# Last layer of a four-layer network: fewer weights sent early, GpSimd places a group, a new order in the tile loop, and VectorE adds two tiles

## The diff under test

SyncE sends three tiles' weights early and the others once all batches are placed. GpSimd places the group before the last one. In the tile loop ScalarE's `hidden_hi` goes behind the next tile's cast and the result of two tiles before, and VectorE's `hidden_lo` goes behind `x3_lo_part`. VectorE, not GpSimd, adds tiles 21 and 22 into `residual`, one after the other.

```diff
+EARLY3 = 3
...
             for t in range(T3):
+                if t == EARLY3:
+                    sp.wait_ge(placed, NG - 1)
+                    sp.wait_ge(placed_pool, 1)
+                    sp.wait_ge(last_placed, 1)
                 if t >= BUFS3:
                     sp.wait_ge(e_out, finished(t - BUFS3))
                 sp.dma_start(wq[:, t % BUFS3, :].bitcast(F32),
...
+            n = NG - 2
+            pool.wait_ge(slots3, 1)
+            _, slots = nc.values_load_multi_w_load_instructions(
+                slot3[0:1, n * G:(n + 1) * G], engines=POOL, min_val=0, max_val=SL3 - 1,
+                skip_runtime_bounds_check_because="the table holds slots")
+            pool.wait_ge(x3_fill, 32)
+            pool.wait_ge(q_x3, n + 1)
+            for j in range(G):
+                last = pool.tensor_copy(x3s[:, bass.ds(slots[j], 1), :].rearrange("p a s -> p (a s)"), res[:, n * G + j, :])
+            last.then_inc(placed_pool, 1)
...
-            with pool.Fori(0, T3 // 2) as i:
+            with pool.Fori(0, (T3 - 2) // 2) as i:
                 for par in range(2):
                     add3(2 * i + par, par)
             if T3 % 2:
-                add3(T3 - 1, 0)
+                add3(T3 - 3, 0)
...
-                if g >= 3:
+                if g >= 3 and g - 3 < NG - 2:
                     place(g - 3)
             place(NG - 1)
...
             def tile3(t, j, result=True, more=True):
                 silu(t, j % 2, j % BUFS3)
-                hi3(t, j % 2)
                 if more:
                     act.wait_ge(e_in, 2 * t + 2)
                     x3_hi_part(t + 3, j % 3)
                 if result:
                     result3(t - 2, j % 2, (j - 2) % BUFS3)
+                hi3(t, j % 2)
...
             def tile3(t, j, more=True):
                 mul3(t, j % 2, j % BUFS3)
-                lo3(t, j % 2)
                 if more:
                     x3_lo_part(t + 3, j % 3)
+                lo3(t, j % 2)
...
+            for t in range(T3 - 2, T3):
+                _, rows = nc.values_load_multi_w_load_instructions(
+                    batch3[0:1, TB3 * t:TB3 * (t + 1)], engines=DVE, min_val=0, max_val=BP - 1,
+                    skip_runtime_bounds_check_because="the table holds batches and empty ones")
+                dve.wait_ge(e_out, finished(t))
+                if t == T3 - 2:
+                    dve.wait_ge(e_add, T3 - 2 + CREDIT)
+                else:
+                    dve.wait_ge(last_add, 1)
+                for q in range(TB3):
+                    row = res[:, bass.ds(rows[q], 1), :].rearrange("p a s -> p (a s)")
+                    last = dve.tensor_tensor(row, row, zs3[:, t % 2, q, :], ALU.add)
+                last.then_inc(last_add, 1)
...
-            pe.wait_ge(e_add, T3 + CREDIT)
+            pe.wait_ge(last_add, 2)
```

More of the change, by code:

```diff
@@ L307, in build @@
         q_mm, q_tok, q_turn, q_x3 = (sem("l2_" + n) for n in ("mm", "tok", "turn", "x3"))
-        x3_fill, placed, last_placed = sem("x3_slots_filled"), sem("x3_placed"), sem("x3_last_placed")
+        x3_fill, placed, placed_pool, last_placed = (
+            sem("x3_" + n) for n in ("slots_filled", "placed_act", "placed_pool", "last_placed"))
         ld_q = [sem(f"ld_tile_weights3_{i}") for i in range(BUFS3)]
@@ L312, in build @@
             sem("l3_" + n) for n in ("x_hi", "x_lo", "in", "silu", "mul", "hi", "lo", "down", "out", "add"))
+        last_add = sem("l3_last_added")
         y_turn, y_act, y_dve, stored = sem("out_turned"), sem("out_even"), sem("out_odd"), sem("out_stored")
@@ L489, in _ @@
                     pool.tensor_tensor(hsl[:, n % 2, :], hs[:, :], hsh[:, n % 2, :].bitcast(F32), ALU.subtract).then_inc(l_hsl, 1)
+            n = NG - 2
[8 more added lines that the diff above has]
+            last.then_inc(placed_pool, 1)
             pool.wait_ge(batches3, 1)
             pool.wait_ge(q_x3, NG)
-            pool.wait_ge(placed, NG)
+            pool.wait_ge(placed, NG - 1)
             pool.wait_ge(last_placed, 1)
@@ L686, in tile3 @@
                     result3(t - 2, j % 2, (j - 2) % BUFS3)
+                hi3(t, j % 2)
             act.wait_ge(last_placed, 1)
-            act.wait_ge(placed, NG)
+            act.wait_ge(placed_pool, 1)
+            act.wait_ge(placed, NG - 1)
             for t in range(3):
```

## The program it belongs to

```python
x = x + _L2_cond_ref(x, cond_8, ...)          # third layer
# fourth layer, _L3_cond_ref:
expert = jnp.argmax(opcode_onehot, axis=-1)   # one expert for each batch
wu, bu = (W_up[expert], b_up[expert])         # wg, bg and wd, bd in the same way
up = jnp.einsum('bsd,bhd->bsh', x, wu) + bu[:, None, :]
gate = jnp.einsum('bsd,bhd->bsh', x, wg) + bg[:, None, :]
hidden = jax.nn.silu(up) * gate
out = jnp.einsum('bsh,bdh->bsd', hidden, wd) + bd[:, None, :]
x = x + out
```

## Baseline

| | |
|---|---|
| time, median of 3 | 436.77 us (436.69 to 438.51) |
| profiled execution | 438.11 us, its span 436.4 us |
| TensorE matmul busy | 385.1 us (88%) |
| VectorE busy | 300.3 us (69%) |
| ScalarE busy | 243.7 us (56%) |
| GpSimd busy | 239.2 us (55%) |
| first matmul of the last layer | at 359.56 us |
| first of the output turns | at 426.72 us |

### Its profile

One profiled execution on the slowest core, in us unless ns is written; L12 is line 12 of the kernel. 1 busy time (PEld: TensorE's weight loads), 2 busy tenths in 40 slices (PEclk: granted clock), 3 DMA queues, 4 the chain that ended last, 5 costly groups with the idle time before them and its releaser, 6 DMA issues.

```text
span 436.4 us, 9420 instructions
## 1 busy us (share of the span) xinstructions
PE 385.1 (88%) x2287; PEld 321.9 (74%) x2289; DVE 300.3 (69%) x587; ACT 243.7 (56%) x607; POOL 239.2 (55%) x917
## 2 busy tenths in 40 slices
PE   7788877998988999999999999999899939998955
PEld 3566655766976778888889999997577619888845
DVE  3587777772777777777777767767867625777732
ACT  5555555742433445555555555555856375777742
POOL 1553463423475675757576686774486100666681
PEclk9699999999999999999999999999999977999997
DMA  7807787639456689898857667650600820777705
GB/s 265 346 9 259 268 327 230 280 152 401 171 191 239 250 272 300 308 242 267 273 196 271 214 234 280 229 205 2 240 38 2 353 84 2 308 307 315 300 1 192
DMA packets 17763, 96.27 MB, mean 221 GB/s; under 512 B 5186, under 2 KB 5738, under 8 KB 12906
## 3 DMA queue, kind: packets, MB, share of 16 engines
q1 hardware_dynamic: 17738, 95.98, 60.6%
HBM read 62.36 MB, written 15.47 MB: 178 GB/s over the span
## 4 chain that ended last, share of the span: by engine, by line
DVE 34%; issue 19%; ACT 18%; PE 16%; POOL 6%; POOLq 3%; DMA 1%; DVEq 1%; SPq 1%; ACTq 0%
DVE ps L879 14%; PE ps L1159 11%; ACT hidden_hi L564 10%; POOL residual L506 5%; DVE ps L864 4%; ACT hidden_hi L545 3%; DVE hidden_lo L883 3%; DVE hidden_lo L868 3%; ACT gelu_out L559 2%; DVE w_hi_lo L955 2%; PE ps L1335 2%; POOLq L498 1%; ACT w_bot L628 1%; PE ps L1429 1%; DMA b<-in_b_layer 1%
## 5 line engine op out<-in xcount | busy, mean ns | idle before, releaser
L1159 PE MATMUL ps<-tile_x,expert_weights 128*128 128x384 f32 x672 | 148.6, 345 | 10.4 <-DVE hidden_lo L883 8.0
L1159 PEld LDWEIGHTS ps<-tile_x,expert_weights 128*128 128x128 f32 x672 | 113.8, 188 | 28.7 <-DVE hidden_lo L883 23.5
L460 POOL TENSOR_TENSOR residual<-residual,tile_out 128x32 f32 x336 | 76.0, 264 | 62.3 <-DVE tile_out L889 62.3
L564 ACT CAST hidden_hi<-ps 128x384 fp32r<-128x384 f32 x112 | 53.8, 480 | 94.5 <-DVE ps L879 91.3
L883 DVE TENSOR_TENSOR hidden_lo<-ps,hidden_hi 128x384 fp32r<-128x384 f32 x112 | 62.5, 558 | 48.4 <-ACT hidden_hi L564 46.0
L1159 PE MATMUL ps<-hidden_hi,expert_weights 128*128 128x384 f32 x224 | 75.5, 337 | 1.0 <-DVE hidden_lo L883 1.0
L450 POOL CAST tile_x<-x_hi_lo 128x64 fp32r x336 | 63.0, 239 | 18.2 <-issue 18.1
L879 DVE TENSOR_TENSOR ps<-gelu_out,ps 128x384 f32<-128x384 f32 x112 | 62.4, 557 | 8.4 <-ACT gelu_out L559 6.6
L1159 PE MATMUL ps<-x_hi_lo,shared_weights 128*128 (+1 forms) x192 | 57.3, 427 | 12.3 <-DVE hidden_lo L868 10.6
L506 POOL TENSOR_TENSOR residual<-residual,tile_out 128x32 f32 x184 | 39.6, 252 | 45.1 <-ACT tile_out L675 30.6
L559 ACT ACTIVATE gelu_out<-ps 128x384 f32<-128x384 f32 x112 | 55.7, 498 | 6.8 <-PE ps L1159 6.8
(11 more groups left out here) (161 smaller groups left out, 534.4 us busy)
## 6 DMA issues: line engine op xcount, KB each, us to landing
expert_weights<-expert_weights_split SPq DMA_DIRECT2D x28, 1536.0 KB, 6.6
tile_weights<-w_hi_lo SPq DMA_DIRECT2D x23, 770.5 KB, 3.6
expert_weights_split<-expert_weights SPq DMA_DIRECT2D x8, 1536.0 KB, 8.8
weight_stage<-in_w_layer SPq DMA_DIRECT2D x8, 768.0 KB, 5.7
w_hi_lo<-in_w_layer SPq DMA_DIRECT2D x8, 384.0 KB, 7.6
x_raw<-in_x_feature SPq DMA_DIRECT2D x4, 512.0 KB, 6.3
x_slots<-in_x_feature SPq DMA_DIRECT2D x1, 2048.0 KB, 7.6
out<-out_rows SPq DMA_DIRECT2D x8, 256.0 KB, 2.2
```

Source lines behind the costliest of these rows:

```text
L460: last = pool.tensor_tensor(row, row, zs[:, par, q, :], ALU.add)
L564: act.copy(hh[:, c, 0:NT], bank(2 * c + 1, NT)).then_inc(f_hi, 1)
L1159: last = pe.matmul(out, w[a], m[b], start=start and n == 0, stop=stop and n == 2)
```

## Timing with the edit

The edit saved 3.6% of the run time.

The changed kernel takes 421.44 us (median of 4 runs, 421.34 to 421.66) against 436.84 us for the kernel before: 15.4 us less, a ratio of 0.964 with a 95% interval of 0.9616 to 0.9663. The forecast was 425.8 us with a range of 420.5 to 430.8 us.

What follows compares the result with a forecast made beforehand. Before the last layer, ScalarE copying batches into slots was taken as the bound. Placing 5.5, first matmuls 1.5, loop 2.5 and end 1.5 us sum to 11 us, from 436.77 to 425.8 us, range 420.5 to 430.8.

Steps and rivals of the forecast that it cites:

- Placing: Ahead of the last layer: ScalarE's copying of batches into slots was to get 5.5 us shorter.
- TensorE's slow first matmuls after its gap: Start of the last layer: eleven matmuls took 2.69 us after 7.46 us idle; a short gap was to save 1.5 us.
- The pace of the engines: Tile loop: ScalarE, VectorE and TensorE were to need 2.25 us per tile instead of 2.58 us.
- either to hold the loop at 2.58 us or to follow ScalarE: Tile loop: GpSimd's 0.86 us gap its own, no gain, or following ScalarE, 6 us; about even chances, 2.5 us counted.
- GpSimd's group: Ahead of the last layer: one group (0.66 + 2.00 us) was to move from ScalarE to GpSimd, free by then.
- VectorE's two tiles at the end: End of the kernel: output turns wait 4.77 us for GpSimd's last adds; two tiles on VectorE were to save 1.5 us.
- The copying price: End of the kernel: VectorE's adds of a tile were priced from its eight copies, which took 1.06 us.

## Review

### Why the range held and the sizes of the steps did not

The main cause of the 15.4 us is the tile loop. A tile takes 2.14 instead of 2.58 us, and the 22 intervals between the `hidden_hi` of 23 tiles (ScalarE's upper part of a tile's product) shrink from 56.08 to 47.43 us, by 8.65 us. Two things were needed for that, and the runs separate them. The new orders of ScalarE and VectorE set the faster pace. GpSimd had to keep step with it, and with whole weight transfers it did so to the end only in kernels that gave it a block of instructions ahead of its loop. The second cause is the placing of batches, 5.4 us. Added one after the other, each against its own runs of the kernel before: the two orders alone took 4.2 us off (434.36 us); with three tiles sent early it was 6.8 us (431.80); with GpSimd placing a group as well 14.9 us (423.26); with VectorE's two tiles, the whole change, 15.4 us. The last of these steps is not clear of noise.

- **Placing, said to give 5.5 us.** Right: 5.40 us from the third group's copies to the first matmul. The mechanism was right too. Slot numbers load slowly while weight transfers are in flight: ScalarE's load of the sixteen numbers of the fifth group took 3.75 us before and 1.29 us after, where loads with no transfer in flight took 1.02 us, and its gap there fell from 3.40 to 0.94 us. With six tiles sent early again the load took 3.86 us, the gap was 3.51 us, and the kernel took 426.17 us. The group that GpSimd took over spares ScalarE 0.66 + 2.00 us.
- **TensorE's slow first matmuls after its gap, said to give 1.5 us.** Mis-sized: from the first matmul to the first `hidden_hi` 0.62 us were gained. Before, TensorE had idled 7.46 us, its granted clock was 0.50 (1.2 GHz) in all of that stretch, and 36 matmuls took 7.41 us, 206 ns each. After, it idled only 2.07 us, but the granted clock was 0.50 again from 0.7 us behind the first matmul on, and the first 24 matmuls took 4.59 us, 191 ns each, where the loop later needs 118 ns each at 1.00 (2.4 GHz). In the profiled execution with all adds on GpSimd the clock stayed at 1.00 after 2.02 us of idling, and the stretch took 2.73 us, 1.24 less than before: the forecast gain hangs on whether the clock falls, and with a gap of 2 us it did so in one execution and not in the other.
- **The pace of the engines, said to be 2.25 us a tile.** A little too slow: it is 2.14 us, and TensorE, not the chain of ScalarE and VectorE, appears to set it: it was busy 10.00 of 10 us. And it holds for 22 intervals, not 18. That the orders must change together was not said, and is so: with ScalarE's order changed and VectorE's not the pace was 2.47 us, the kernel 428.8 us.
- **GpSimd, said with even chances either to hold the loop at 2.58 us or to follow ScalarE, so that 2.5 us were counted.** This is the step that failed, by 6.2 us. The gap of 0.86 us between GpSimd's tiles belonged to neither side of that alternative: it was GpSimd's own, but not of a fixed length. It is the loading of row numbers, slowed by the weight transfers. In the kernel before, the load of a tile's eight numbers took 0.97 to 1.38 us in the loop and 0.57 us once the transfers were over; in the changed kernel it took 0.58 to 0.98 us from tile 3 on, with the same transfers but at other moments of them. With the transfers cut to 64 columns (the rest of those weights left out) and only the orders changed, every load took 0.56 to 0.57 us, GpSimd started 0.25 us after the end of `tile_out` (the result that it adds) instead of 0.98, the pace held 2.14 us to the end, and the kernel took 427.06 us. VectorE's `x3_lo` (the low part of a later tile's input) was a rival, as it ended 0.56 to 0.60 us ahead of most of GpSimd's starts in the kernel before; with it cut to 32 columns the start stayed 0.98 us after `tile_out`. With whole transfers and the new orders, GpSimd from tile 10 on either kept gaps of mostly 0.18 to 0.28 us or fell to gaps of up to 1.5 us, behind loads of up to 1.6 us, and ScalarE, which needs a free `tile_out` buffer, then waited for it.
- **GpSimd's group, counted only for what it spares ScalarE.** It gives about 4 us more in the loop. Without it the 22 intervals took 51.4 to 51.7 us, in three kernels; with it 47.2 to 47.4 us. A block of sixteen register loads and 32 small memsets in its place, which places nothing, did the same: 47.56 us, and the kernel took 12.1 instead of 6.8 us less than the kernel before. So that part of the gain is not from the placing. What in such a block does it is open in part. The traces have GpSimd's register instructions, and its loop, the same in all eleven kernels but for the count, runs otherwise with a block ahead of it: in all five kernels with one, GpSimd goes on 0.16 us after the branch that ends a round of two tiles, in all six without one 0.26 us. The load that follows starts 1.11 us after the start of the adds before it with the block, and 1.29 us without. From tile 10 on, loads took 0.57 to 0.84 us with the idle block and 0.83 to 1.59 us without it. No run changes this time alone, so that it decides the step is argued and not shown. A loop that lies otherwise in the instruction memory would be a reason, but the instruction queues carried the same 10 and 15 packets in all these kernels, so no trace shows more instructions being fetched. The Trainium skill, "Runtime: NRT & Kernel Launch", section "Instruction fetch mechanics", states that a taken branch to a page that is no longer held forces a fetch by DMA; the equal packet counts speak against that here.
- **VectorE's two tiles at the end, said to give 1.5 us.** Mis-sized: 0.8 us in the traces from the last `hidden_hi` to the output turns, and 0.5 us between the kernels with and without it (14.9 and 15.4 us less than before). Without GpSimd's group it was 1.6 us (6.8 and 8.4 us less); in both cases the intervals of the two ratios overlap. The copying price was nearly right, 1.10 us a tile, but VectorE could start only when GpSimd's last tile ended (406.47 us), and its own row loads left a gap of 0.67 us between the two tiles.

So the range held because one step that was too small, the loop, was partly made up by two that were too large. That is luck: with the loop as measured and the other steps as forecast, the sum would have been 17.2 us, or 419.6 us, below the range.

### What to carry to other kernels

Before an engine is called a bound by its busy time and its gaps, ask what fills the gaps: here they were loads of numbers into registers, whose length hung on the transfers in flight (0.57 us with none, up to 1.6 us with some), so a trace at one pace did not tell the gap at another. The timeline does not list such loads, but the view by source line has their lengths, in the trace of the kernel before already. An order changed on one engine of a chain may gain little until its partner's order changes too (2.35 of 8.65 us here). And where one engine only just keeps step, take each part of a change out by itself: a part that seems to do one thing (a group placed) can be worth more for another (the engine keeps step).

### What the runs showed of the hardware

- A load of sixteen slot numbers by ScalarE took 1.01 to 1.23 us with no transfer in flight, and 3.2 to 3.9 us while 770 KB tiles were being copied one after the other at about 400 GB/s; its gap ahead of the copies was 0.4 to 0.9 us in the first case and 2.8 to 3.5 us in the second. A load of eight row numbers by GpSimd took 0.57 us and up to 1.6 us. ScalarE's sixteen copies between SBUF tiles took 2.00 to 2.11 us in both cases. The Trainium skill, "SBUF — State Buffer", section "Who interferes with whom", states that DMA never contends with a compute engine; for the copies the traces agree, for the register loads they show a price all the same.
- GpSimd's eight adds took 1.73 us, but 1.89 to 2.02 us where all of VectorE's `x3_lo`, which reads two SBUF operands, ran during them. The last `x3_lo` of the changed kernel and the adds around it (timeline):

```profile
396.62 1.94 POOL L526 TENSOR_TENSOR residual<-residual,tile_out 128x32 f32 x8 [0.18 <-POOL residual L526]
396.77 0.42 DVE L1150 TENSOR_TENSOR tile_x<-x_slots,tile_x 128x256 fp32r<-128x256 f32 x1
...
398.80 1.74 POOL L526 TENSOR_TENSOR residual<-residual,tile_out 128x32 f32 x8 [0.24 <-POOL residual L526]
```

  The Trainium skill, "SBUF — State Buffer", section "Who interferes with whom", states that a VectorE instruction with two SBUF inputs contends with a GpSimd instruction that reads SBUF; these rows agree, at about 0.2 us a tile.
- After idling 2.07 us TensorE's first 24 matmuls took 4.59 us in the changed kernel, where the granted clock fell to 0.50 (1.2 GHz) from 353.3 to 356.7 us, but 3.06 us after 2.02 us in the kernel with all adds on GpSimd, where it stayed at 1.00 (2.4 GHz).
- GpSimd went on 0.16 us after the branch of its loop in the five kernels with a block of instructions ahead of the loop, and 0.26 us in the six without.
